# Four graph-attention layers: opening and layer boundaries rebuilt, one-step mask bytes, ScalarE casts in layer 1

### What does this kernel compute?

```python
e = jax.nn.leaky_relu(h1 + h2.T)              # h1, h2: two scores of each node; layer 1 has no leaky_relu
attention = jax.nn.softmax(jnp.where(adj > 0, e, NEG), axis=1)
out = attention @ h                           # layers 1 to 3: h = x @ W (+ bias); layer 3: elu behind it
```

### Which lines change?

- Opening: x is summed over all nodes by 64 matmuls with a column of ones (`sum_input`) instead of by GpSimd; the constants of layers 1 to 3 are made on VectorE between the scores; y of parts 1 to 3 is made by ScalarE (`values0`) instead of GpSimd.
- Maximum: instead of GpSimd's all-reduce, the 128 partial maxima go on a diagonal (`tdiag`), a matmul with ones spreads them to all partitions, and VectorE reduces them.
- Mask bytes in layer 0: of the four pieces of a part, VectorE compares two instead of three, and ScalarE makes two with one Sigmoid each instead of one with Relu and Sign.
- Layer 1: ScalarE casts every fourth chunk; y is made by VectorE in pieces of 2, 2 and seven times 4 chunks from v in PSUM; ScalarE's high part is one operation a piece.
- Layers 2 and 3: `y_full` is made in four parts, three of them during the first superblock.

The core of the diff:

```diff
+EVERY = 4
+PIECES = [2, 2] + [4] * 7
+COMPARED = 2
+SQUASHED = TILES - COMPARED
@@ gpsimd
-            for q in range(S // 2):
-                add_input(q)
             for l in range(LAYERS):
-                pool.wait_ge(tpart_made, l + 1)
-                nc.gpsimd.partition_all_reduce(tmax[:, :], tpart[:, :], P, RMAX).then_inc(tmax_made, 1)
                 if l:
-                    for q in range(S if l == 1 else AHEAD):
+                    for q in range(len(PIECES) if l == 1 else AHEAD):
                         low_values(l, q)
-                if l == 0:
-                    for q in range(S // 2, S):
-                        add_input(q)
-                    for m in range(1, PARTS):
-                        pool.wait_ge(exps_made, 1)
-                        b = slice(PB * m, PB * (m + 1))
-                        nc.gpsimd.tensor_tensor(
-                            y[:, b, 0:D], X[:, b, :],
-                            vcol[:, b].rearrange("p (q a) -> p q a", a=1).broadcast_to([P, PB, D]),
-                            ALU.mult).then_inc(y0_more, 1)
@@ scalar
-                nc.scalar.activation(adj_in[:, t, :].bitcast(F32), adj_in[:, t, :], ACT.Relu)\
-                    .then_inc(piece_positive, 1)
...
-                nc.scalar.activation(bytes_in[:, t, :], adj_in[:, t, :].bitcast(F32), ACT.Sign)\
-                    .then_inc(piece_signed, 1)
+                nc.scalar.activation(bytes_in[:, t, :], adj_in[:, t, :], ACT.Sigmoid, bias=half[:, :], scale=STEEP)\
+                    .then_inc(piece_squashed, 1)
...
+            def high_values(q):
+                n = 2 * PIECES[q]
+                act.wait_ge(y_raw_made, q + 1)
+                nc.scalar.activation(y1_r[:, 2 * STARTS[q]:2 * STARTS[q] + n, 0, :], y1_raw[:, q % 3, 0:n, :],
+                                     ACT.Copy).then_inc(y_high_made, 1)
...
+            def cast_chunk(s, k):
+                c = EVERY * k + EVERY - 1
+                if k % CASTS == 0:
+                    act.wait_ge(mask_loaded[k // CASTS], 16 * (s + 1))
+                act.wait_ge(pair_free, (S + s) * NC + c + 1)
+                k = 2 * (c % CHUNKS)
+                bits = quads[:, c // CHUNKS, :, k // QB, :, k % QB:k % QB + 2].rearrange("p t i b -> p b t i")
+                nc.scalar.activation(bits_r[:, c % RING, :, :].rearrange("p b (t i) -> p b t i", t=TILES), bits,
+                                     ACT.Copy).then_inc(cast_made, 1)
...
+                if l:
+                    nc.scalar.activation(V_PS, vcol[:, :], ACT.Exp).then_inc(v_kept, 1)
...
+            def values0(m):
+                for k in range(PB * m, PB * (m + 1)):
+                    done = nc.scalar.activation(y[:, k, 0:D], X[:, k, :], ACT.Identity, scale=vcol[:, k:k + 1])
+                done.then_inc(y0_more, 1)
@@ tensor
                     pe.transpose(ps[:, 2, 0:P], Wl[l][:, :], ident[:, :]).then_inc(w_turned, 1)
+                    sum_input(l)
...
+            def sum_input(k):
+                pe.wait_ge(x_loaded[k], 16)
+                for b in range(PB * k, PB * (k + 1)):
+                    last = pe.matmul(X_SUM, X[:, b, :], ones[:, 0:1], start=b == 0, stop=b == NB - 1)
+                if k == PARTS - 1:
+                    last.then_inc(x_summed, 1)
...
             def between(l):
                 if l == 0:
+                    pe.wait_ge(fills_made, 2)
+                    sum_input(0)
+                    make_constants()
+                if l == 1:
+                    pe.wait_ge(piece_kept, TILES * PARTS * S)
+                pe.wait_ge(tdiag_made, l + 1)
+                pe.matmul(ps[:, T_BANK, 0:P], ones[:, :], tdiag[:, :], start=True, stop=True)\
+                    .then_inc(tparts_spread, 1)
+                if l == 0:
+                    pe.wait_ge(arows_kept, 3)
                     spread_w(0, 0)
...
                     if l == 1:
-                        pe.wait_ge(pair_made, (S + s) * NC + c + 1)
+                        if c % EVERY == EVERY - 1:
+                            pe.wait_ge(cast_made, act_casts(s, 0) + c // EVERY + 1)
+                        else:
+                            pe.wait_ge(pair_made, dve_casts(s, 0) + c - c // EVERY + 1)
@@ vector
-                nc.vector.tensor_reduce(tpart[:, :], scores[:, :, 1], AX.X, ALU.max).then_inc(tpart_made, 1)
-                dve.wait_ge(tmax_made, l + 1)
+                chain.then(nc.vector.tensor_reduce(tpart[:, :], scores[:, :, 1], AX.X, ALU.max))
+                dve.wait_ge(ident_made, 1)
+                nc.vector.tensor_scalar(tdiag[:, :], ident[:, :], tpart[:, 0:1], None, ALU.mult)\
+                    .then_inc(tdiag_made, 1)
+                dve.wait_ge(tparts_spread, l + 1)
+                chain.then(nc.vector.tensor_reduce(tmax[:, :], ps[:, T_BANK, 0:P], AX.X, ALU.max))
...
-                    for t in range(TILES - 1):
+                    for t in range(COMPARED):
                         compare_piece(0, 0, t)
-                    make_constants()
...
+            def raw_values(q):
+                n = 2 * PIECES[q]
+                b = slice(2 * STARTS[q], 2 * STARTS[q] + n)
+                if q >= 3:
+                    dve.wait_ge(y_made, q - 2)
+                v = V_PS[:, b].rearrange("p (k a) -> p k a", a=1)
+                nc.vector.tensor_copy(y1_raw[:, q % 3, 0:n, DL:D], v)
+                nc.vector.tensor_tensor(y1_raw[:, q % 3, 0:n, 0:DL], X[:, b, 0:DL], v.broadcast_to([P, n, DL]),
+                                        ALU.mult).then_inc(y_raw_made, 1)
...
-                        step(l, s, slot, m, c, c % RING)
+                        if l != 1 or c % EVERY != EVERY - 1:
+                            step(l, s, slot, m, c, c % RING)
...
+                        if l > 1 and first and c == CHUNKS // 2 and m + 1 < PARTS:
+                            full_values(m + 1)
```

More of the change, by code:

```diff
@@ L18 @@
 AHEAD = 1
+EVERY = 4
+CASTS = CHUNKS // EVERY
+PIECES = [2, 2] + [4] * 7
+STARTS = [sum(PIECES[:q]) for q in range(len(PIECES))]
+COMPARED = 2
+SQUASHED = TILES - COMPARED
+STEEP = 100.0
 SLOPE = [0.01, None, 0.2, 0.2]
@@ L224, in gat4, with mean_bank @@
         X_SUM = ps[:, 3, 0:1]
-        MEAN_BANK = 0
+        T_BANK = 5
+        V_PS = ps[:, T_BANK, P:P + NB]
+        def mean_bank(l):
+            return 4 if l else 2
         HAS_S = (0, 2, 3)
@@ L249, in y_count, with dve_casts, act_casts @@
         def y_count(l, q):
-            return (l - 1) * S + q
+            return q if l == 1 else len(PIECES) + (l - 2) * S + q
+        def dve_casts(s, m):
+            return S * NC + (s * PARTS + m) * (CHUNKS - CASTS)
+        def act_casts(s, m):
+            return (s * PARTS + m) * CASTS
         block = ctx.enter_context(nc.Block())
@@ L290, in load_part @@
             def load_part(l, s, m):
-                if l == 1 or (l == 2 and isinstance(s, int)):
-                    sp.wait_ge(pair_made, ((l * S + s - 1) * PARTS + m + 1) * CHUNKS)
+                if l == 1 and isinstance(s, int):
+                    sp.wait_ge(pair_made, ((S - 1) * PARTS + m + 1) * CHUNKS)
+                elif l == 1 or (l == 2 and isinstance(s, int)):
+                    before = s - 1 if l == 1 else S - 1
+                    sp.wait_ge(pair_made, dve_casts(before, m + 1))
+                    sp.sem_inc(sp_waited, 1)
+                    sp.wait_ge(cast_made, act_casts(before, m + 1))
                 else:
@@ L323, in norm @@
                 nc.gpsimd.tensor_tensor(shift[:, :], minus[:, :], rstd[:, :], ALU.mult).then_inc(norm_ready, 1)
[L325 to L330, removed]
             def add_new(l, s):
-                pool.wait_ge(x_new, l * S + s + 1)
-                add_x(l, s, Xnew[:, :, :])
+                n = l * S + s
+                pool.wait_ge(x_new, n + 1)
+                if not (isinstance(n, int) and n == 0):
+                    pool.wait_ge(x_added, n)
+                nc.gpsimd.tensor_tensor(xsums[:, :, :], xsums[:, :, :], Xnew[:, :, :], ALU.add).then_inc(x_added, 1)
             def zero_sums(l):
@@ L459, in high_values @@
                     act.wait_ge(y_made, y_count(l, q - 1))
-                for t in range(0 if l == 1 else 1, TILES, 1 if l == 1 else 2):
+                for t in range(1, TILES, 2):
                     k = TILES * q + t
[L462 to L466, removed]
@@ L517, in between @@
                 if l == 0:
-                    sign_piece(0, 0)
+                    act.wait_ge(half_made, 1)
+                    for t in range(COMPARED, TILES):
+                        squash_piece(0, 0, t)
                     for t in range(TILES):
                         keep_piece(0, 0, t)
+                if l == 1:
+                    high_values(0)
+                    high_values(1)
                 act.wait_ge(mean_summed, l + 1)
-                nc.scalar.activation(mean[:, :], ps[:, MEAN_BANK, 0:D], ACT.Copy).then_inc(mean_kept, 1)
+                nc.scalar.activation(mean[:, :], ps[:, mean_bank(l), 0:D], ACT.Copy).then_inc(mean_kept, 1)
```

(138 more changed lines are left out.)

73 lines of the change are left out of this document (30 added, 43 removed).

### What does the profiler show before the change?

The page is one execution under the profiler, slowest core; times in us unless marked ns, Lnnn a source line. Parts: engine busy times, 40 slices in busy tenths (PEclk is TensorE's granted clock), DMA queues, the critical chain, the costliest instruction groups (busy, mean ns, idle before and its releaser), DMA issues.

```text
span 3439.6 us, 57264 instructions
## 1 busy us (share of the span) xinstructions
PE 3253.3 (95%) x16957; PEld 2458.8 (71%) x16957; DVE 3227.4 (94%) x6665; ACT 1399.0 (41%) x2191; POOL 1539.4 (45%) x1282
## 2 busy tenths in 40 slices
PE   3999999999999799999799999999979999999998
PEld 3999999999999678888565555555545555555555
DVE  8998899989989799999899999999989999999998
ACT  2554454455545410000344444444436444444443
POOL 3000000000000211111487777878768877777776
PEclk8999999999999899999899999999989999999999
DMA  6887788877878334444222222222212222222220
GB/s 240 319 332 290 307 315 319 316 295 297 333 294 324 120 141 156 144 148 152 92 77 90 79 80 78 91 80 89 79 68 77 89 79 78 96 85 76 91 79 31
DMA packets 87531, 561.13 MB, mean 163 GB/s; under 512 B 10384, under 2 KB 11536, under 8 KB 21776
## 3 DMA queue, kind: packets, MB, share of 16 engines
q1 hardware_dynamic: 75840, 541.10, 42.0%
q10 hardware_dynamic: 11472, 17.44, 1.4%
HBM read 474.62 MB, written 71.30 MB: 159 GB/s over the span
## 4 chain that ended last, share of the span: by engine, by line
PE 48%; issue 18%; POOL 18%; DVE 12%; ACT 2%; DVEq 0%; POOLq 0%; ACTq 0%; DMA 0%
PE ps L720 17%; POOL split_lo L345 16%; PE ps L758 13%; PE ps L764 8%; DVE pair L940 4%; PE ps L774 3%; PE ps L772 2%; PE ps L771 2%; PE ps L638 2%; DVE split L940 1%; DVE bytes_in L812 1%; POOL xsums L330 1%; POOL rstd L321 1%; DVE bits_r L937 1%; DVE G L968 1%
## 5 line engine op out<-in xcount | busy, mean ns | idle before, releaser
L345 POOL TENSOR_TENSOR split_lo<-split,split_hi 128x512 fp32r<-128x512 f32 x1024 | 1290.6, 1288 | 334.2 <-ACT split_hi L589 331.7
L764 PE MATMUL ps<-full,y_full 128*128 128x512 f32 x2048 | 1047.6, 593 | 3.5 <-DVE full L940 3.5
L720 PE MATMUL ps<-y,pair 128*128 128x129 f32 x8192 | 973.4, 277 | 13.7 <-DVE pair L940 13.7
L720 PEld LDWEIGHTS ps<-y,pair 128*128 128x128 f32 x8192 | 948.8, 193 | 25.9 <-DVE pair L940 18.4
L589 ACT ACTIVATE split_hi<-split 128x512 fp32r<-128x512 f32 x1024 | 625.5, 628 | 826.6 <-DVE split L940 784.5
L771 PE MATMUL ps<-split_hi,y_split_r 128*128 128x512 f32 x1024 | 811.8, 793 | 0.0
L940 DVE SCALAR_TENSOR_TENSOR full<-ps,ccol,mask 128x512 f32<-128x512 f32 x1024 | 761.8, 744 | 22.4 <-PE ps L764 0.9
L940 DVE SCALAR_TENSOR_TENSOR split<-ps,ccol,mask 128x512 f32<-128x512 f32 x1024 | 759.8, 742 | 0.0
L940 DVE SCALAR_TENSOR_TENSOR pair<-w_rows,ccol,mask 128x512 f32<-128x512 f32 x1024 | 719.5, 759 | 3.5
L321 POOL TENSOR_TENSOR rstd<-spread,power 128x4 f32<-128x4 f32 x64 | 75.8, 1184 | 1343.4 <-DVE minus L1002 1343.4
L758 PE MATMUL ps<-bits_r,y_r 128*128 128x512 f32 x2048 | 472.1, 391 | 10.0 <-issue 6.2
(11 more groups left out here) (104 smaller groups left out, 1764.9 us busy)
## 6 DMA issues: line engine op xcount, KB each, us to landing
adj_in<-in_adj_dram SPq DMA_DIRECT2D x256, 1024.0 KB, 6.8
mask<-mask_scratch SPq DMA_DIRECT2D x192, 1024.0 KB, 4.8
mask_scratch<-mask SPq DMA_DIRECT2D x64, 1024.0 KB, 4.2
X<-Xnew ACTq DMA_DIRECT2D x48, 256.0 KB, 4.1
X<-in_x_dram SPq DMA_DIRECT2D x4, 1024.0 KB, 11.4
out_dram<-Xnew ACTq DMA_DIRECT2D x16, 256.0 KB, 2.0
arows<-in_L_gnn_a_dram ACTq DMA_DIRECT2D x1, 128.0 KB, 6.0
W<-in_L_gnn_W_fc_dram ACTq DMA_DIRECT2D x1, 64.0 KB, 10.0
```

The costliest lines, as they stand in the source:

```text
L345: nc.gpsimd.tensor_tensor(split_lo[:, c % RING, :], split[:, c % RING, :], split_hi[:, c % RING, :].bitcast(F32), ALU.subtract).then_inc(l ...
L720: mm = pe.matmul(sums0(slot)[:, t, 0:VC], pair[:, c % RING, b, t * P:(t + 1) * P], y[:, PB * m + 2 * c + b, :], start=False, stop=end and ...
L764: pe.matmul(to, y_full[:, c, :], full[:, c % RING, :], start=opens, stop=False, skip_group_check=True).then_inc(full_free, 1)
```

### How fast was the old version?

| | before |
|---|---|
| median of 3 runs (lowest, highest) | 3437.01 us (3436.67, 3439.28) |
| profiled execution: time, span | 3441.41 us, 3439.6 us |
| TensorE matmul busy | 3253.3 us (95%) |
| VectorE busy | 3227.4 us (94%) |
| GpSimd busy | 1539.4 us (45%) |
| ScalarE busy | 1399.0 us (41%) |
| DMA, mean | 163 GB/s |

### What happened to the run time?

New time over old: 0.9951, so close to no change.

The changed kernel takes 3421.00 us (median of 9 runs, 3415.24 to 3428.97) against 3438.27 us for the kernel before in the same comparison: ratio 0.9951, 95% interval 0.9941 to 0.9962. The profiled execution took 3422.37 us, its span is 3420.6 us.

What follows compares the result with a forecast made beforehand. The prediction took TensorE to set the order almost everywhere, with gains mostly where it stands idle. Its terms 21 + 7 + 7 + 14 + 8 = 57 us saved gave 3380 us, 8 times in 10 between 3360 and 3404.

Steps and rivals of the forecast that it cites:

- Opening: Before the first aggregation matmul: start moves from 66.95 us to an estimated 46 us, 21 us saved.
- Layer 0: Layer 0 over its whole length: one piece less on VectorE removes TensorE's waits for pairs, about 8 us saved.
- Boundary 0 to 1: Between layers 0 and 1: all-reduce wait of 4.87 us becomes about 1, first-y wait of 5.77 roughly 2.5; 7 us saved.
- First superblock of layer 1: Start of layer 1: TensorE runs below its later pace, losing 11 us, of which 7 us are won back.
- Layer 1 past its first superblock: Rest of layer 1: TensorE is busy throughout, so ScalarE's casts relieve a VectorE that limits nothing; 0 us.
- Boundaries 1 to 2 and 2 to 3: Later layer boundaries: all-reduce (4 us) and three quarters of the 4.38 us y_full saved, 7 us each, 14 us in all.
- The feared other side: ScalarE releases pieces late: 2 us TensorE wait on each of 64 piece groups adds 128 us, 3516 us; slower given 0.04.

### Why was the prediction wrong?

The forecast was 3380 us (3360 to 3404), 57 us saved; the kernel got faster by 17 us, 3438.27 to 3421.00 us. The direction held, the size did not. What was gained comes from layer 0 (21.05 us) and the three boundaries (14.48 us), and the opening and the first superblock of layer 1 took back 16.38 us of it. Term by term, by the traces (19.0 us of span):

- **Opening, 21 us forecast as saved: 9.10 us lost. This step failed, and it is 30 of the 38 us between forecast and trace.** The forecast had the first aggregation matmul at 46 us, with the constants of later layers out of the way and 64 "small" matmuls fitted in. It came at 76.05 us. The main cause of the small gain is that the change put two things in front of the global maximum that were not there: the constants of layers 1 to 3, whose last load lands at 29.1 us while x and the first pieces are being loaded too, and three quarters of the sum of x, 6.62 us each. With one matmul instead of 16 a quarter the first aggregation matmul came at 63.88 us (whole kernel 3404.74 us); with all of them kept and the constants made behind the maximum at 57.05 us (3400.30 us); with both at 47.90 us (3388.49 us), near the 46 us of the forecast. So the new order costs 19.00 us by itself, and the sum another 9.15 us, which that last run saves by leaving out 60 of the 64 matmuls; a kernel with the whole sum that starts at 48 us was not run. The order could be read from the diff (the sum stood inside the loop over the constants, and the spreading of the maximum behind it in TensorE's program). The price of the matmuls was put at next to nothing without a row, and measured they are 0.43 us each, 27.43 us for the 64. Such a row stood in the trace of the kernel before: four matmuls of one moving column (eight records), 1.74 us at a granted clock of 0.50, which makes 28 us for 64.

```profile
52.64 1.74 PE L685 MATMUL ps<-ones,xsums 128*128 128x1 f32 x8
```

- **Layer 0, 8 us forecast, 21.05 us measured.** The mechanism, VectorE's relief, was right, the term too small by 13 us. With VectorE comparing three pieces of four again, layer 0 took 1093.4 us and the whole kernel 3436.99 us, level with the kernel before and 16.0 us behind the changed one; so the gain is VectorE's relief, and the one-step bytes on ScalarE show none by themselves. The forecast took the 8.6 us that TensorE waited for pairs in 600 us for the whole layer; over its 1092.5 us they make 15.7, and the profile lists 13.7. Of these 9.3 went. In all TensorE's idle time fell by 12.7 us and its time shown as busy by 8.4 us, for the same 9260 records. About 4.4 of the 8.4 us go with the clock, which was granted at 0.50 for 28.55 us of the layer before and 19.66 us after (a run with the same layer 0 and 37.55 us at 0.50 took 1079.23 us for it); what the other 4 are, no run shows. The Trainium skill, Perfetto Trace Analysis, in "Identifying the Most-Contended Engine", says that matmul busy time is no good measure of how near TensorE is to its peak; the trace agrees in that the same records took 1059.57 us of it before and 1051.18 us after.
- **Boundary 0 to 1, 7 us forecast, 6.40 us measured**: right. The all-reduce's wait of 4.87 us became about 1.5 us (diagonal, matmul, reduction), and the first y pieces come sooner, though a table load on ScalarE of 1.28 us now stands in front of them.
- **First superblock of layer 1, 7 us forecast as saved, 7.28 us lost.** This step failed too. The forecast thought that fewer casts on VectorE and larger y pieces would let TensorE start at its pace; but the change also moved the multiplication of x by v onto VectorE, in between the casts. ScalarE's casts are not to blame: with VectorE casting everything the superblock took 49.79 instead of 44.53 us. With y multiplied out by ScalarE on top of that it took 37.37 us, as before the change (37.25). Each y piece needs VectorE, then ScalarE, then GpSimd in turn, and in the changed kernel GpSimd waits 4.00 us in front of every second piece, with ScalarE multiplying 1.0 to 1.1 us in front of each. In the trace VectorE's six casts take 2.10 us while GpSimd rests and 5.29 us beside its low parts, and a low part 7.08 us beside casts against 2.5 us: the two engines hold each other up as well. The Trainium skill, SBUF — State Buffer, "Who interferes with whom", describes casts on VectorE in some modes and GpSimd as sharing one pair of ports, which the first takes for its whole instruction while the other waits; the rows agree with that. That lengthening of the casts is there with ScalarE multiplying too (2.5 to 3.1 us a cast), so it alone does not explain the 7 us. About 3 of them (an estimate) are the clock: it was granted at 0.50 behind the last wait, and 24 records took 0.36 instead of 0.24 us each. So what the boundary gained, this stretch gave back: 60.82 us for both together before, 61.70 us after. That the 14 us too many here and the 13 us too few in layer 0 nearly cancel in the sum is luck.
- **Layer 1 past its first superblock, 0 forecast, 0.11 us measured**: right. TensorE set the pace there, and a quarter of the casts off VectorE (230 of 240 us busy before) moved nothing.
- **Boundaries 1 to 2 and 2 to 3, 14 us forecast, 8.08 us measured.** The steps saved are there (the all-reduce, three quarters of `y_full`), but the second is worth little, as another chain stood right behind it. At the boundary 1 to 2 the way from the partial maxima to the maximum fell from 4.6 to 1.5 us, the way from v to the layer's first matmul only from 5.95 to 5.27 us. By TensorE's timeline after the change (start us, us), spreading the row factors, which waits for ScalarE's diagonals, now ends just ahead of that matmul:

```profile
1675.57 2.08 PE L724 MATMUL ps<-w_diag,ones 128*128 128x512 f32 x2 [0.54 <-ACT w_diag L503]
1678.58 2.04 PE L838 MATMUL ps<-full,y_full 128*128 128x512 f32 x2 [0.94 <-DVE full L1044]
```

- **The feared other side**, ScalarE releasing pieces late, did not come: it was 602.65 of 1071.45 us busy in layer 0, and the waits of TensorE from 300 to 900 us name no piece of ScalarE's.

### What carries over to other kernels?

When work is moved to another engine, write down what then stands in front of the first result on that engine, in program order, with a duration for each from the trace: here constants that land at 29 us and a sum of 27 us were put ahead of a maximum that needed neither, and the first aggregation matmul came at 76 us; with the constants behind the maximum it came at 57 us, with most of the sum left out as well at 48 us. A wait read in a window has to be scaled to its layer, and relieving the feeding engine can gain more than the waits that the profile lists (9.3 us of them and 21 us of time here); the test is to put one piece back and time it. And a stretch in which several engines hand a tile to one another is not sped up by giving the fullest of them a further link.

### What did the runs show of the hardware that was not expected?

- Four matmuls of one moving column with 128 x 128 fp32 weights (eight records) took 1.74 us in the kernel before and 1.71 us in the changed kernel (at 1671.53 us), both at a granted clock of 0.50, the lower level (1.2 GHz): 0.43 us each. The 64 of the sum ran at that pace (27.43 us), and so did transposes that move 128 columns right behind them (8 records in 1.80 us, 0.22 us each; with a granted clock of 1.00, 4 in 0.44 us). So at that level one column was as dear as 128. The trace holds no granted clock for the stretch of the sum, so that its level is inferred from the pace, and no run shows such a matmul at the higher level (2.4 GHz).
- Sigmoid and Exp cost ScalarE 31 table loads of 1.28 us up to the end of layer 0 (16 at the Sigmoid, 15 at the Exp), 39.7 us in all, and one more at the boundary 0 to 1. Only the first, at 64.42 us in the opening, and that last one lie on the chain. The kernel before, with Relu and Sign beside Exp, has one load in the whole program. The groups of ScalarE's instructions after the change:

```profile
L443 ACT ACT_TABLE_LOAD x16 | 20.5, 1283 | 0.3
...
L496 ACT ACT_TABLE_LOAD x15 | 19.2, 1283 | 0.3
...
L526 ACT ACT_TABLE_LOAD x1 | 1.3, 1283 | 4.4 <-DVE vcol L975 4.4
```

The Trainium skill, ScalarE: Activation LUTs, "What ACT_TABLE_LOAD costs", gives about 1283 ns for the load, which is what the rows show.
